# TensorE's order in the attention stage: scores ahead of the turn, and other work in place of two dummies

**Profile.** The page is one execution under the profiler, slowest core; times in us unless marked ns, Lnnn a source line. Parts: engine busy times, 40 slices in busy tenths (PEclk is TensorE's granted clock), DMA queues, the critical chain, the costliest instruction groups (busy, mean ns, idle before and its releaser), DMA issues. The chain is left out here.

```text
span 630.8 us, 40775 instructions
## 1 busy us (share of the span) xinstructions
PE 580.2 (92%) x17503; PEld 476.8 (76%) x17503; DVE 383.3 (61%) x1096; ACT 385.6 (61%) x783; POOL 311.6 (49%) x450
## 2 busy tenths in 40 slices
PE   1899999998899899999999999999999999989996
PEld 1587777776467788887887887887887887867774
DVE  4446666664256367588588588588588588343332
ACT  1357666676558348568668668668668668244442
POOL 2767677763167455555655655655655654100000
PEclk9979999999889799999999999999999999999999
DMA  2500000100000011011011011111011011000000
GB/s 61 146 18 11 9 8 12 28 2 2 3 3 1 21 36 42 25 35 40 26 34 53 25 37 44 32 38 38 25 50 38 25 41 38 3 13 0 13 13 13
DMA packets 26264, 17.40 MB, mean 28 GB/s; under 512 B 3020, under 2 KB 25700, under 8 KB 26212
## 3 DMA queue, kind: packets, MB, share of 16 engines
q1 hardware_dynamic: 24388, 14.11, 7.8%
q0 software_dynamic: 672, 2.12, 1.2%
q10 hardware_dynamic: 1152, 0.53, 0.3%
HBM read 15.27 MB, written 1.48 MB: 27 GB/s over the span
## 5 line engine op out<-in xcount | busy, mean ns | idle before, releaser
L458 POOL TENSOR_TENSOR T<-Q,W 128x368 f32<-128x368 f32 x192 | 182.4, 967 | 162.7 <-issue 145.4
L606 ACT ACTIVATE Q<-P 64x368 f32<-64x368 f32 x384 | 195.3, 508 | 89.0 <-DVE P L816 80.2
L948 PEld LDWEIGHTS bank<-P 46*46 46x46 f32 x6144 | 155.1, 122 | 34.1 <-issue 26.3
L948 PE MATMUL bank<-P 46*46 46x46 f32 x6144 | 168.9, 208 | 7.6 <-DVE P L816 3.2
L948 PE MATMUL bank<-W 46*46 46x46 f32 x6144 | 166.7, 208 | 0.0
L948 PEld LDWEIGHTS bank<-W 46*46 46x46 f32 x6144 | 151.1, 121 | 0.1
L806 DVE SCALAR_TENSOR_TENSOR W<-Q,bank 128x368 f32<-128x368 f32 x192 | 101.9, 531 | 27.1 <-PE bank L948 20.0
L816 DVE SCALAR_TENSOR_TENSOR P<-T,bank 128x368 f32<-128x368 f32 x160 | 85.1, 532 | 35.1 <-PE bank L948 32.6
L642 ACT ACTIVATE hT<-bank,b_sb 128x360 f32<-128x360 f32 x128 | 69.7, 559 | 54.5 <-PE bank L948 52.0
L948 PE MATMUL bank<-xnT,w1c 128*128 x168 | 61.9, 491 | 11.3 <-issue 11.3
L914 DVE SCALAR_TENSOR_TENSOR acc<-bank,wt,acc 120x128 f32<-120x128 f32 x144 | 41.6, 344 | 47.3 <-PE bank L948 47.3
(11 more groups left out here) (133 smaller groups left out, 766.7 us busy)
## 6 DMA issues: line engine op xcount, KB each, us to landing
w2c<-in_L_ffn_w SPq DMA_DIRECT2D x42, 128.0 KB
w1c<-in_L_ffn_w SPq DMA_DIRECT2D x42, 128.0 KB, 2.0
w_sb<-in_L_ffn_w POOLq DMA_DIRECT2D x2, 1024.0 KB, 7.4
pat<-in_x SPq DMA_DIRECT2D x24, 60.0 KB
out<-outb SPq DMA_DIRECT2D x24, 60.0 KB
wqkv_sb<-in_L_attn_w_qkv ACTq DMA_DIRECT2D x1, 192.0 KB, 2.7
band<-scratch SPq DMA_DIRECT2D x2, 66.1 KB
cn<-in_consts ACTq DMA_DIRECT2D x1, 72.0 KB, 1.8
```

The source lines that it names most:

```text
L458: pool.tensor_tensor(out=T[g], in0=Q[g], in1=W[g], op=ALU.add).then_inc(s_t[g], 1)
L606: ins = act.activation(Q[g][to, :, :], P[g][fro, :, :], ACT.Copy, scale=T_IN)
L948: return pe.matmul(out, lhsT, rhs, start=start, stop=stop, skip_group_check=True)
```

**Old kernel.**

- time, median of 3 runs: 633.38 us (631.23 to 635.68)
- profiled execution, its time: 632.56 us
- profiled execution, its span: 630.8 us
- mean granted clock: 0.981
- TensorE matmul busy: 580.2 us, 92%
- ScalarE busy: 385.6 us, 61%
- VectorE busy: 383.3 us, 61%
- GpSimd busy: 311.6 us, 49%

**Reference program.**

```python
h = patches(x) @ W + b                                    # embedding
y = layernorm(layernorm(h)) * gamma + beta                # left-padded to N = 64
q, k, v = split(y @ w_qkv)                                # 8 heads of 16, l = N // 64 = 1
attn1 = softmax(q @ k_l^T); attn2 = softmax(q_l @ k_l^T); attn3 = softmax(q_l @ k^T)
z = attn2^T / (max column sum * max row sum)
for _ in range(6):                                        # pseudo-inverse
    xz = attn2 @ z
    z = 0.25 * z @ (13 * I - xz @ (15 * I - xz @ (7 * I - xz)))
out = attn1 @ (z @ (attn3 @ v)) + conv(v, res_kernel)
h = h + layernorm(h) + out @ w_out + b_out
h = h + top-2 experts(layernorm(h))
```

**Modification.** For each group the scores of the next group are made ahead of the turn. Between the turn and the products stand the embedding (g = 0), a dummy (g = 1), the norm's transposes (g = 2), or the patches (g = 3) followed by the next block's first scores. In the last block, which has no next one, a dummy stands there in every group. So blocks 0 to 6 have one dummy each (before: three) and the last block four (before: three).

```diff
                 for g in range(GR):
                     i, late = blk * GR + g, not (first and g == 0)
+                    if g < 3:
+                        scores(blk, g + 1)
                     if late:
                         turn(i - 1, (g - 1) % 2)
-                    if g < 3:
-                        scores(blk, g + 1)
-                    elif more:
-                        scores(blk + 1, 0)
                     if more and g == 0:
                         embed(blk + 1)
-                    if more and g == 2:
+                    elif more and g == 2:
                         normed(blk + 1)
+                    elif ahead and g == 3:
+                        patches(blk + 2)
+                    elif g != 3 or not more:
+                        keep_warm()
+                    if g == 3 and more:
+                        scores(blk + 1, 0)
                     if late:
                         products(i - 1, (g - 1) % 2)
                     if more and g == 2:
                         qkv(blk + 1)
-                    if ahead and g == 3:
-                        patches(blk + 2)
-                    if g != 2:
-                        keep_warm()
```

**Effect.** The kernel now needs 1.2% more time.

The change made the kernel slower. Six executions of the changed kernel have a median of 641.96 us (636.45 to 657.27), six of the kernel before 633.18 us (629.58 to 635.68). The ratio is 1.0125, 95% interval 1.0078 to 1.0172; it leaves out two executions of the changed kernel, at 655.29 and 657.27 us, that lay over 1.5% above its fastest. The forecast was 624.5 us, with a range of 618 to 632 us.

The account below looks back on a forecast made before the run. Stage A was taken as bound by TensorE's issue order. Seven blocks saving 1.40 us, less 0.7 us for the last block's added dummy, gave 633.4 - 9.1 = 624.3 us; predicted 624.5 us, range 618 to 632 us.

Parts of the forecast that it names:

- The two dummies: Blocks 0 to 6, stage A: removing two dummies on the path saves 0.65 and 0.75 us, 1.40 us a block.
- 0.77 us of slack at one turn: Stage A: GpSimd's scaled rows landed 0.77 us before the turn needing them, so some tenths a block may return as waits.
- Embedding, patches and the norm's transposes: Blocks of stage A: this work only moves; the forecast gave it no term in the sum.
- The earlier scores: Blocks of stage A: they take no work away, only keep the softmax chain far enough ahead; no term in the sum.
- The last block: End of stage A: one dummy more, about 0.7 us; earlier scores may gain as much as waits of some tenths cost.
- some tenths lost elsewhere: Blocks of stage A: some tenths a block may come back as waits, taken as equal to the last block's gain.
- The way to a longer time: Stage A: fewer columns lower the clock; two or three half-clock stretches, 4 us each, about 637 us; over 1% slower: 0.08.
- The row that the forecast leaned on: Stage A, 36 to 40 us: the clock fell to 0.52 although TensorE was busy 4.00 of 4 us.
- The sum of 624.3 us: Whole kernel: 633.4 us less 9.1 us, the gain from 7 x 1.40 - 0.7.

**Why the prediction was wrong.**

The main cause of the longer time is a wait that the new order made. The change puts the patches between the turn and the next block's first scores. The patches are written into PSUM bank 0, which ScalarE still reads: the values, v of the next block, lie there, and ScalarE works in order and copies them out only after the copy of the turn, so TensorE stood idle 1.34 us a block in front of the patches, and the next scores came 1.53 us later than without the wait. With the patches in another bank, everything else as changed, the block took 15.48 us and the kernel 624.69 us; with the wait the block took 17.01 us and the kernel 641.96 us. With that one move made alone in the old kernel the block went from 16.47 to 17.96 us and the kernel took 645.05 us, beside 631.72 us. Six blocks have the wait, which is some 6 x 1.53 = 9.2 us of the 17.1 us between the spans of the profiled executions with it and without it, 639.9 and 622.8 us. The Trainium skill bears on this under "PSUM — Partial Sum Buffer", section "Engine vs sequencer instructions", where ScalarE's queue is called strict FIFO; the trace agrees, with the values' copy at 100.36 us behind the one of XT at 99.88 us.

The rest, about 7.9 us, is the clock: the profiled execution of the changed kernel ran a second stretch of some 20.5 us, from about 43.6 to 64.1 us, at half clock, soon after TensorE had stood idle 1.24 us in front of the patches at 41 to 42 us, and the block there took 25.77 us for 18.24 us without the wait (1.53 us of that is the wait itself). That the stretch follows from the wait is supported, not proven. Without the wait, all four executions had clocks of 0.982 or more with only one dummy a block, and the wait made in the old order, with three dummies, brought two such stretches, each some 2 us after a wait. But the five later blocks of the changed kernel stood idle for 1.34 us in the same place, and none lost the clock. With the wait partly or nearly filled by dummies the times still spread from 632 to 647 us. And the old order with only the scores moved ahead, where nothing waits in front of the patches, had such a stretch too, of about 7 us. The Trainium skill, "TensorE: Matmul & The Clock Gate", section "A second HAM failure mode: psum-queue depth-cycling", tells of a kernel whose short idle times between groups of matmuls made the clock go up and down; the stretch after the wait goes that way, the blocks that kept their clock do not.

Step by step:

- The two dummies were put at 1.40 us a block, all on the path. Wrong: taken out alone they gave 0.35 us a block (16.47 to 16.12 us) and no time (632.56 beside 632.74 us, ratio 1.0002). The forecast took the distance from a dummy's start to the next turn for its price. The turns behind the dummies did come 1.09 us sooner, but at the turn of g = 2, where TensorE needs X, 0.75 us of it was lost again: its matmuls stood idle 0.70 us for X instead of 0.26 us. The forecast had read 0.77 us of slack at one turn and not looked at the turn of g = 2, where the kernel before already had 0.26 us of wait for X.
- Embedding, patches and the norm's transposes were said only to move, at no price. This is the step that failed most: moving the patches put a buffer's wait on the path, 1.53 us a block where the forecast had nothing. The row of the values' copy (91.76 us in the kernel before) and the line of the wait, `wait(pe, s_vals, blk)`, were both there to be read.
- The earlier scores were taken as worth nothing. With the wait gone they, together with the work in the turn's copy, are worth 16.12 - 15.48 = 0.64 us a block; made alone, with nothing in the turn's copy of g = 1, they cost 1.0 us (17.47 us, 641.58 us).
- The last block was put at a gain as large as some tenths lost elsewhere: from the last copy to normT to the first row of stage B it came out 1.43 us shorter.
- The way to a longer time was named as a lower clock from fewer matmul columns, at about 637 us (by its own 4 us a stretch, two stretches end at 632.3 us and three at 636.3 us). The clock did fall, for 20.5 us, and that cost some 8 us. The lack of dummies is at most a part of it. With the same one dummy a block and the patches in another bank the second stretch was gone. With two dummies taken out of the old order the profiled execution did have about 24 us at half clock in stage A for about 10 us before, but the mean clocks were only a little lower, 0.969 to 0.983 beside 0.976 to 0.989, and the time was the same. The row that the forecast leaned on, 0.52 with TensorE busy 4.00 of 4 us, is from the kernel with all its dummies.

The sum of 624.3 us is near what the kernel takes with the patches in another bank, 624.69 us. That is chance in part: 0.35 us from the dummies and 0.64 us from the order make 0.99 us a block, not 1.40, and the first block (16.09 for 18.51 us) and the stretch from the last copy to normT to stage B (27.06 for 28.31 us) gave the rest. The first block was short with the scores ahead of the turn (16.05 us in the changed kernel, 15.78 us with that move alone) and 17.96 to 18.92 us with the scores in their old place; the forecast had no such term. The kernel with the most dummies in its waits is the exception, with 19.54 us, and why stays open.

**What to carry to other kernels.**

When an operation moves ahead in one engine's order, list every semaphore that it waits for, and ask for each when its releaser runs in the new place; a shared PSUM bank with an in-order reader behind other copies is such a wait, and another bank can take it away. A dummy's duration is its price only if nothing else would have waited there: look at every wait for data in the block, not at one. Work moved out of the shadow of a copy has to be replaced there, or the copy comes onto the path.

**What the runs showed of the hardware.**

The granted clock in the records is not the whole truth near the start. In the kernel with the wait filled further the stretch 24 to 34 us is recorded at 1.00, but a dummy in it took 1.49 us, as long as two at 92.50 us; in all eight kernels traced the first products with the weights of q and k, at 18.5 to 18.8 us, took 2.82 us where they later take 1.50 us at full clock, also at a recorded 1.00. The durations of like rows are the better witness there.

Executions of one kernel differed: with the wait partly filled by one dummy, ten of them took 632.39 to 646.97 us at mean clocks of 0.963 to 0.983, while the kernel without the wait stayed within 622.43 to 624.96 us in four. What decides between them was not found.

The clock can fall after an idle time has ended, while TensorE is busy again. In the old order with the patches moved ahead it was 1.00 from 79 to 80 us, with TensorE busy 0.42 of 1.00 us, still 1.00 from 80 to 81 us, with TensorE busy all the time, and 0.50 from 82 to 83 us, again with TensorE busy all the time. It can also fall in the idle time itself: with the two dummies taken out of the old order the mean clock from 151 to 152 us was 0.62, with TensorE busy 0.00 of 1.00 us.
